# GpSimd adds the base to the adapter behind the reciprocal root instead of ahead of the first normalizations

### What does this kernel compute?

```
x = L0(x, cond)      # layer norm, plus tanh(cond @ lin_w.T + lin_b)
x = L1(x, cond)      # conditioned RMS norm, GELU-gated feed-forward, quantized
# L2: weights per sequence
dWd = ((cond @ Wdd.T + bdd) * 0.1).reshape(B, BN, D)
dWu = ((cond @ Wdu.T + bdu) * 0.1).reshape(B, D, BN)
down = relu(x @ (Wd + dWd).T + bd)
x = x + down @ (Wu + dWu).T + bu
# L3
h = gamma * rmsnorm(x) + beta                    # gamma, beta from cond
q, k, v = split(h @ W_q.T), split(h @ W_k.T), split(h @ W_v.T)   # 16 heads of 32
attn = softmax(scale * q @ k.T)
x = x + alpha * (merge(attn @ v) @ W_o.T)
x = x + alpha2 * swiglu(gamma2 * rmsnorm(x) + beta2)
```

### What does the change do?

In every pass GpSimd's addition of the base for sequence t+2 moves from ahead of the normalization of pieces 0 and 1 to behind the reciprocal root, ahead of piece 2. No other engine's program is touched.

```diff
                 nc.gpsimd.tensor_tensor(x1_bu[:, :], x1[n.slot(2)][:, :], bu[:, :], ALU.add).then_inc(s["x1bu"], 1)
-            add_base(t + 2)
             normalize(v, 0)
             normalize(v, 1)
             if n.exists:
...
                 nc.gpsimd.tensor_tensor(st[:, 2:3], st[:, 1:2], g.half_neg[:, :], ALU.pow).then_inc(s["rstd"], 1)
+            add_base(t + 2)
             normalize(v, 2)
```

### Where does the old version spend its time?

How to read it: one execution, slowest core, us unless ns; L and a number is a source line. 1 busy time by engine, 2 the same in 40 slices (tenths; PEclk the granted TensorE clock), 3 DMA queues, 4 the chain that set the end, 5 groups by cost and what they waited for, 6 DMA issues and landing times.

```text
span 2793.1 us, 36667 instructions
## 1 busy us (share of the span) xinstructions
PE 2680.1 (96%) x13265; PEld 2062.3 (74%) x13296; DVE 1227.4 (44%) x2035; ACT 1028.6 (37%) x1915; POOL 709.3 (25%) x698
## 2 busy tenths in 40 slices
PE   4899999999999979999999998999999999999998
PEld 3666677676677757777777776888888888888887
DVE  4743444434444457766777774322222222222222
ACT  3122222222222156666666664433232323333221
POOL 1111121211112244444444432212121121121112
PEclk7999999999999989999999998999999999999999
DMA  6456666566663221121111113212212121121221
GB/s 250 111 141 164 166 163 164 140 170 162 162 158 72 92 90 57 57 75 56 56 56 66 65 65 117 76 50 68 67 55 72 61 69 65 57 76 45 88 71 46
DMA packets 293235, 268.33 MB, mean 96 GB/s; under 512 B 210352, under 2 KB 210352, under 8 KB 291184
## 3 DMA queue, kind: packets, MB, share of 16 engines
q1 hardware_dynamic: 292704, 265.82, 33.1%
q10 hardware_dynamic: 400, 0.72, 0.1%
HBM read 207.57 MB, written 42.14 MB: 89 GB/s over the span
## 4 chain that ended last, share of the span: by engine, by line
PE 76%; issue 10%; POOL 5%; DVE 3%; DMA 3%; ACT 2%; SPq 0%; POOLq 0%; DVEq 0%; ACTq 0%
PE bank L135 22%; PE bank L137 22%; PE bank L136 22%; PE bank L691 4%; PE bank L679 2%; POOL b_prob L868 2%; PE bank L1104 2%; POOL b_x_bu L878 1%; DMA c_d_raw<-in_out_t 1%; PE bank L1179 1%; POOL b_x L893 1%; PE bank L1601 1%; DMA a_hq_t<-a_h_q 0%; PE bank L669 0%; PE bank L1142 0%
## 5 line engine op out<-in xcount | busy, mean ns | idle before, releaser
L135 PE MATMUL bank<-a_up_hi,a_h_hi 128*128 128x512 f32 x1024 | 416.7, 407 | 8.2 <-DVE a_h_lo L541 3.7
L135 PE MATMUL bank<-c_u_hi,c_w_hi 128*128 128x512 f32 x1024 | 403.7, 394 | 0.0
L137 PE MATMUL bank<-a_up_hi,a_h_lo 128*128 128x512 f32 x1024 | 402.1, 393 | 0.0
L137 PE MATMUL bank<-c_u_hi,c_w_lo 128*128 128x512 f32 x1024 | 401.2, 392 | 0.0
L136 PE MATMUL bank<-c_u_lo,c_w_hi 128*128 128x512 f32 x1024 | 401.1, 392 | 0.0
L136 PE MATMUL bank<-a_up_lo,a_h_hi 128*128 128x512 f32 x1024 | 400.9, 392 | 0.0
L1502 DVE TENSOR_TENSOR c_prod<-bank,c_prod 128x512 f32<-128x512 f32 x128 | 88.5, 692 | 642.3 <-PE bank L137 642.3
L1384 POOL TENSOR_TENSOR c_d_lo<-c_d_raw,c_d_hi 128x512 fp32r<-128x512 f32 x128 | 164.6, 1286 | 780.0 <-ACT c_d_hi L1428 780.0
L523 DVE TENSOR_TENSOR a_hidden<-bank,a_hidden 128x512 f32<-128x512 f32 x128 | 88.4, 691 | 472.5 <-PE bank L137 472.5
L135 PEld LDWEIGHTS bank<-a_up_hi,a_h_hi 128*128 128x128 f32 x1024 | 193.6, 189 | 102.9 <-issue 53.7
L395 ACT ACTIVATE a_hidden<-bank 128x512 f32<-128x512 f32 x128 | 76.5, 597 | 439.2 <-PE bank L137 427.9
(11 more groups left out here) (188 smaller groups left out, 4574.2 us busy)
## 6 DMA issues: line engine op xcount, KB each, us to landing
a_ring<-in_gen_t SPq DMA_DIRECT2D x128, 512.0 KB, 4.6
c_d_raw<-in_out_t SPq DMA_DIRECT2D x128, 256.0 KB, 2.9
gen_dram<-a_stage SPq DMA_DIRECT2D x128, 128.0 KB, 5.0
a_x<-in_x SPq DMA_DIRECT2D x32, 256.0 KB, 4.3
a_raw_up_raw<-in_up_t SPq DMA_DIRECT2D x4, 2048.0 KB, 19.3
x_dram<-a_x SPq DMA_DIRECT2D x32, 256.0 KB, 3.0
b_first_adapter<-gen_dram SPq DMA_DIRECT2D x16, 512.0 KB, 3.8
b_adapter<-gen_dram SPq DMA_DIRECT2D x16, 512.0 KB, 3.8
```

The costliest lines, as they stand in the source:

```text
L135: nc.tensor.matmul(out, a[0], b[0], start=first, stop=False)
L137: return nc.tensor.matmul(out, a[1], b[0], start=False, stop=last)
```

### How long did it take before?

| | |
|---|---|
| time, median of 3 runs | 2794.6 us (2794.39 to 2796.1) |
| the profiled execution's own time | 2794.95 us |
| its span | 2793.1 us, 36667 instructions |
| PE (TensorE) busy | 2680.1 us (96%) |
| DVE (VectorE) busy | 1227.4 us (44%) |
| ACT (ScalarE) busy | 1028.6 us (37%) |
| POOL (GpSimd) busy | 709.3 us (25%) |
| chain that ended last | PE 76%; issue 10%; POOL 5%; DVE 3%; DMA 3%; ACT 2% |
| in that chain, by line | POOL b_prob L868 2%; PE bank L1104 2%; POOL b_x_bu L878 1%; POOL b_x L893 1% |

### Faster or slower?

The edit saved 0.79% of the run time.

The changed kernel takes 2771.45 us (median of 4 runs, 2768.45 to 2774.46), the kernel before 2794.49 us beside it (4 runs, 2788.82 to 2796.1). The ratio is 0.9921, 95% interval 0.9907 to 0.9935: 18 to 26 us less. The profiled execution took 2773.2 us, its span is 2771.4 us, 21.7 less than before.

The account below looks back on a forecast made before the run. The prediction took TensorE to set the pace in the attention phase, its one repeated wait being for GpSimd. It took 29 waits of 0.92 us, 26.6 us, off 2794.6 us, giving 2768 us, range 2762 to 2780.

Parts of the forecast that it names:

- The gap ahead of the third piece: GpSimd's wait of 3.00 us ahead of the third piece, claimed to hold the moved addition of 2.43 us.
- The forecast of the other side: Strongest way to slower: TensorE waits 1.9 us before the third piece in each of 29 passes, 2823 us; slower 0.02.
- The rival's own overrun: Addition beside VectorE's splitting of the keys takes twice as long, 4.9 us, and overruns the 3.00 us by 1.9.
- all 26.6 us of TensorE's waits in 29 times: TensorE's waits for GpSimd before the transposes of normalized probabilities: 29 of 0.92 us, nearly all claimed as TensorE time.
- 0.23 us per wait: Pipelining at TensorE's waits for GpSimd, 0.23 us or so each, that could add a little to the gain.

### Why was the prediction right, and which term was off?

**The cause.** GpSimd held the first piece of the probabilities back. In the kernel before it had the adapter's addition next in its program; the adapter landed late in the pass (1191.71 us in the one shown) and the addition of the base took 2.43 us, so a piece whose reciprocals were there at 1188.67 was normalized only from 1194.10 on, and TensorE, which sets the pace, waited for it in nearly every pass. Behind the reciprocal root the addition falls into time in which GpSimd only waited for VectorE. TensorE's waits for normalized pieces fell from 26.6 to 9.7 us, a pass from 21.40 to 20.68 us, and the kernel from 2794.49 to 2771.45 us (ratio 0.9921, interval 0.9907 to 0.9935). The Trainium skill, page "Perfetto Trace Analysis", section "Tensor Engine Instruction (MATMUL, LD_WEIGHTS)", says that GpSimd's queue is strictly first in, first out; the trace agrees, by the 5.43 us between 1188.67 and 1194.10.

**It took the landing and the addition together.** In the old order, an addition cut to 8 columns (0.20 us) with the landing as late as before gave 2771.5 us; the full addition with the adapter loaded earlier gave 2770.71 us. Either one taken away gives all that the reordering gives. In the pass shown the first piece had some 4.5 us to spare: with its normalization of 1.04 us it could have been done at 1189.71, and TensorE was free for it near 1194.22, 0.24 us after it had started its last product. The wait for the landing took 3.04 us (1188.67 to 1191.71) and the addition 2.43; each fits into 4.5 us, and only their sum did not.

The landing was late because SyncE issues the load of the adapter behind the store of x3, and x3 comes from GpSimd's own addition of the residual (L893). In the kernel before, start and duration of that addition, the store and the load:

```profile
1185.10 1.30 POOL L893 TENSOR_TENSOR b_x<-b_x,b_y_alpha 128x512 f32<-128x512 f32 x1 [3.59 <-DVE b_y_alpha L1091]
...
1186.56 0.35 SPq L836 DMA_DIRECT2D x_dram<-b_x  x1
...
1187.68 0.33 SPq L811 DMA_DIRECT2D b_adapter<-gen_dram  x1
```

So GpSimd waited for a transfer that its own addition, over 5 us earlier, had let start. The run with the earlier load changed only this order of SyncE.

**It was the first piece alone.** With the addition moved only behind the first piece, ahead of the second, the kernel took 2771.67 us. And with 1.9 us more put ahead of the first piece, in the old order, it took 2854.8 us against 2790.41, so that the opposite direction holds as well.

**The gap ahead of the third piece held the addition, as forecast.** The gap was 3.00 us and the addition takes 2.40 there, no longer beside VectorE's splitting of the keys (1192.44 to 1194.51) than the 2.43 us of before; 0.63 us are left. The forecast of the other side, that an overrun would be paid for one to one by TensorE and give 2823 us, fell: with a second addition in this gap, which made the third piece 1.2 us late, the kernel took 2771.17 us. The step that it missed is that TensorE takes the third piece 2.38 us after it is normalized (1196.54 to 1198.92 in the changed kernel), so that a gap on GpSimd that is overrun is not yet a wait of TensorE. The rival's own overrun of 1.9 us is also less than these 2.38 us, but 1.2 us is the most that a run shows.

**The size.** The forecast was 2768 us, by a sum that took off all 26.6 us of TensorE's waits in 29 times. Two errors in it work against each other. First, not all of the 29 were the addition's. The last three of the kernel before (start, duration, and in brackets the wait) are:

```profile
1684.42 1.12 PE L1104 MATMUL bank<-keep_ident,b_prob 128*128 128x128 f32 x4 [3.20 <-POOL b_prob L868]
1692.12 1.12 PE L1104 MATMUL bank<-keep_ident,b_prob 128*128 128x128 f32 x4 [2.83 <-POOL b_prob L868]
1703.26 0.66 PE L1104 MATMUL bank<-keep_ident,b_prob 128*128 128x128 f32 x4 [2.74 <-POOL b_prob L868]
```

They lie in the last passes, where no adapter is left to add to. There VectorE's reciprocals themselves come late, at 1682.80, 1690.95 and 1701.86, and GpSimd starts the normalization 0.1 to 0.5 us behind them:

```profile
1682.62 0.18 DVE L1042 RECIPROCAL b_inv<-b_total 128x4 f32<-128x4 f32 x1
...
1690.77 0.18 DVE L1042 RECIPROCAL b_inv<-b_total 128x4 f32<-128x4 f32 x1
...
1701.68 0.18 DVE L1042 RECIPROCAL b_inv<-b_total 128x4 f32<-128x4 f32 x1
```

The changed kernel has these waits too:

```profile
1661.79 0.66 PE L1104 MATMUL bank<-keep_ident,b_prob 128*128 128x128 f32 x4 [3.18 <-POOL b_prob L868]
1668.96 0.92 PE L1104 MATMUL bank<-keep_ident,b_prob 128*128 128x128 f32 x4 [2.45 <-POOL b_prob L868]
1680.22 1.11 PE L1104 MATMUL bank<-keep_ident,b_prob 128*128 128x128 f32 x4 [3.75 <-POOL b_prob L868]
```

With a fourth of 0.31 us in an early pass they are the 9.7 us that remain. So 25 waits went, of 17.5 us in all (26.6 - 3.20 - 2.83 - 2.74 - 0.31), 0.70 us each and not 0.92. So the sum took off 9.1 us too much: a total over its count hid a short tail of long waits with another cause.

Second, a wait costs more than its row shows. In the pass read for the forecast (of the kernel before, with the transposes at 1195.19) the row says 0.83 us; but from the last product to the transposes it was 1.21 us, where it is now 0.24, so 0.97 us were lost. The row counts its wait from the end shown for the last product, 1194.37 (1193.98 + 0.39), though in a run without gaps the next one starts 0.23 or 0.24 us after it. The transposes themselves gave way to the next instruction after 0.49 us behind the wait (1195.19 to 1195.68) and now do so after 0.43 (1188.48 to 1188.91); that instruction, before and after:

```profile
1195.68 1.02 PE L1179 MATMUL bank<-b_first_adapter,b_down 128*128 128x512 f32 x2
```

```profile
1188.91 1.02 PE L1179 MATMUL bank<-b_first_adapter,b_down 128*128 128x512 f32 x2
```

That is 0.2 us more than the row has, in this pass and in that of the longest of the 25 waits (1.61 us by its row, 1.81 lost). Taken for all 25 it is an estimate of 5 us; 17.5 + 5 is 22.5 us, and the spans differ by 21.7. The forecast named 0.23 us per wait for this, as something that "could add a little", and left it out of its sum. The measured 2771.45 us lies 3.5 us above the forecast, and that it lies so near is in part luck, since the two errors go against each other. The same section of "Perfetto Trace Analysis" in the Trainium skill says that the end of a TensorE instruction is computed by the profiler and not observed; no run here can show that.

### What carries over to other kernels?

Before taking a wait's total off the time, list the single waits: those in the first and last passes often have another cause and stay. For an engine that works in order, ask of each instruction when its own input arrives; one whose input comes late and whose output is wanted late belongs behind those that are wanted soon, or its input is to be loaded earlier, which here gave the same. Measure slack at the engine that sets the pace, from the end of the work to its use: a full gap on a helper engine cost nothing here as long as that was positive.

### What did the runs show of the hardware?

In the run with two additions ahead of the first piece, TensorE waited 1.88 to 3.60 us for it in each of 27 repeated passes, and in six of them, behind waits of 2.27 to 2.60 us, the transposes and the products behind them ran at half speed. Behind the other waits, the longest among them, the products kept their speed. Two stretches of that run (their length, busy time and count of TensorE, its weight loads, VectorE, ScalarE and GpSimd, then the granted clock, 1.00 being 2.4 GHz, the DMA share and GB/s):

```profile
1183.70:1186.00 2.30, 2.14 (x6) 1.48 (x7) 0.00 (x0) 0.60 (x1) 1.10 (x2) 0.50 0.00 0
1203.00:1211.00 8.00, 5.72 (x40) 4.04 (x33) 4.01 (x7) 2.57 (x5) 6.24 (x4) 1.00 0.06 23
```

The first follows a wait of 2.35 us and has the clock at 1.2 GHz; the second holds a wait of 2.28 us and stays at 2.4 GHz. In the slow one the two products of `down` read:

```profile
1184.77 1.92 PE L1181 MATMUL bank<-b_adapter,b_down 128*128 128x512 f32 x2
```

At full clock they take 1.02 us. From the transposes to the next scores such a pass took 3.29 us (1183.86 to 1187.15), against 1.71 us in the pass of the kernel before (1195.19 to 1196.90): 1.58 us more. The six such passes took 1.42 to 1.58 us more each, 9.0 us in all, which with the 50.1 us of longer waits is about the 58.1 us between the spans. In the kernel before, none of the 25 waits that the change removed, of at most 1.61 us, had slow transposes behind it, so no part of the change's gain is the clock's. What decides between the passes that lost the clock and those that did not was not tried.

GpSimd's addition of a 128x1024 tile to itself into another tile took 1.89 us (median of 32, in the changed kernel with a second addition), where adapter plus base, in place, takes 2.37 to 2.42 us (medians over the runs). Whether the single input or the other output makes the difference was not tried.
